# Twelve unread bf16 products in each of the second layer's last expert tiles

### Which function is being tuned?

```python
x = x + _L0_gnn_ref(_layernorm(x), adj, L0_gnn_h0, L0_gnn_y)
x = x + _L0_ffn_ref(_layernorm(x)[None], ...)[0]
x = x + _L1_gnn_ref(_layernorm(x), adj, adj, L1_gnn_weight, L1_gnn_bias)
x = x + _L1_ffn_ref(_layernorm(x)[None], ...)[0]

def _L1_ffn_ref(x, gate_w, gate_b, W1, b1, W2, b2):
    ...
    probs = jax.nn.softmax(xf @ gate_w + gate_b, axis=-1)
    top2_vals, top2_idx = jax.lax.top_k(probs, 2)
    ...
    def step(acc, params):
        w1, bb1, w2, bb2, we = params
        h = jax.nn.gelu(xf @ w1 + bb1, approximate=False)
        y = h @ w2 + bb2
        return (acc + we[:, None] * y, None)
```

### Which lines change?

In the second layer's `run_tiles`, PE does twelve products of two constant bf16 matrices of 128 x 128, `every` (all ones) and `upper` (a triangle of ones), into the first 128 columns of `abank`, after the next tile is turned in and before the two down parts of the present tile. They wait for no semaphore and signal none, and nothing reads what they write.

```diff
--- before.py
+++ after.py
@@ -831,6 +831,11 @@
                 if q >= 2:
                     tile_down_part(t, q - 2)
 
+        def keep_busy():
+
+            for i in range(12):
+                pe.matmul(abank[:, 0:P], every[:], upper[:], start=True, stop=True)
+
         def run_tiles(layer):
 
             last = (layer + 1) * TILES
@@ -842,6 +847,8 @@
                         tile_down_part(t, hb - 2)
                 if t + 1 < last and t % TILES != EARLY - 1:
                     turn_in(t + 1)
+                if layer == 1:
+                    keep_busy()
                 tile_down_part(t, hid - 2)
                 tile_down_part(t, hid - 1)
                 if t % TILES == EARLY - 1:
```

### Where does the old version spend its time?

One profiled execution on the slowest core, in us unless ns is written; L12 is line 12 of the kernel. 1 busy time (PEld: TensorE's weight loads), 2 busy tenths in 40 slices (PEclk: granted clock), 3 DMA queues, 4 the chain that ended last, 5 costly groups with the idle time before them and its releaser, 6 DMA issues.

```text
span 1546.1 us, 21817 instructions
## 1 busy us (share of the span) xinstructions
PE 1356.2 (88%) x6590; PEld 842.9 (55%) x6590; DVE 950.1 (61%) x2701; ACT 647.3 (42%) x1098; POOL 538.2 (35%) x490
## 2 busy tenths in 40 slices
PE   5998999999999999998699999999999999846670
PEld 2443444444544444456588887466666666735560
DVE  6875868686776767684423224777777777442334
ACT  2454443443444444444234444655555555312220
POOL 2102020211212020213545553255545565675562
PEclk9999999999999999999899999999999999987785
DMA  9689899797888787885376543888898888425445
GB/s 310 248 338 337 308 339 353 248 330 253 323 285 314 267 319 268 304 248 200 116 254 225 176 161 110 329 300 294 299 302 294 302 301 265 143 68 168 131 133 204
DMA packets 116593, 392.91 MB, mean 254 GB/s; under 512 B 19732, under 2 KB 45363, under 8 KB 87056
## 3 DMA queue, kind: packets, MB, share of 16 engines
q1 hardware_dynamic: 73408, 330.86, 61.9%
q10 hardware_dynamic: 30256, 37.08, 7.0%
q0 software_dynamic: 12832, 23.81, 4.3%
HBM read 337.38 MB, written 59.51 MB: 257 GB/s over the span
## 4 chain that ended last, share of the span: by engine, by line
PE 51%; issue 12%; DVE 11%; another core or an unknown queue 4%; POOL 4%; ACT 3%; DMA 3%; SPq 0%; DVEq 0%; POOLq 0%; ACTq 0%
PE agg L713 14%; PE d L807 8%; PE s L697 5%; PE d L761 4%; PE u L792 3%; POOL rows_scratch L1776 3%; PE u L794 2%; PE d L651 2%; DVE adj_over_wb L378 2%; PE agg L874 2%; PE d L771 2%; PE u L793 2%; PE agg L879 1%; ACT h L1077 1%
## 5 line engine op out<-in xcount | busy, mean ns | idle before, releaser
L713 PE MATMUL agg<-m,xn 128*128 128x512 f32 (+1 forms) x800 | 401.4, 588 | 0.0
L1537 DVE TENSOR_TENSOR m<-s,ring 128x512 f32<-128x512 f32 (+1 forms) x400 | 268.3, 676 | 176.7 <-PE s L697 116.7
L1041 ACT ACTIVATE mabs<-m 128x512 f32<-128x512 f32 (+1 forms) x400 | 243.1, 619 | 317.5 <-DVE m L1537 269.7
L697 PE MATMUL s<-ymov,ysta 128*128 128x512 f32 (+1 forms) x400 | 247.9, 623 | 40.0 <-DVE m L1537 19.4
L1785 POOL DMA_INDIRECT y_scratch<-yo,ids x216 | 211.5, 979 | 162.0 <-DVE yo L1428 83.1
L1776 POOL DMA_INDIRECT rows_scratch<-xrow,idx x160 | 186.1, 1163 | 176.1 <-DVE idx L1296 92.8
L713 PEld LDWEIGHTS agg<-m,xn 128*128 128x128 f32 x800 | 152.7, 191 | 64.7 <-issue 43.5
L697 PEld LDWEIGHTS s<-ymov,ysta 128*128 128x128 f32 x400 | 75.7, 191 | 194.5 <-issue 101.3
L1762 POOL TENSOR_TENSOR rstd<-vareps,mhalf 128x4 f32<-128x4 f32 x30 | 38.3, 1277 | 394.5 <-DVE vareps L1190 394.5
L378 DVE TENSOR_TENSOR adj_over_wb<-ring,adj_over_wb 128x512 fp32r<-128x512 f32 (+1 forms) x216 | 138.8, 673 | 46.5 <-ACT adj_over_wb L1141 42.3
L1141 ACT CAST adj_over_wb<-ring 128x512 fp32r<-128x512 f32 (+1 forms) x216 | 126.7, 608 | 54.6 <-PE agg L881 50.2
(11 more groups left out here) (242 smaller groups left out, 1988.1 us busy)
## 6 DMA issues: line engine op xcount, KB each, us to landing
ring<-in_adj_in SPq DMA_DIRECT2D x180, 1024.0 KB
ring<-in_adj_out SPq DMA_DIRECT2D x30, 1024.0 KB
wb<-blob_scratch SPq DMA_DIRECT2D x27, 834.0 KB
rows_scratch<-yo ACTq DMA_DIRECT2D x81, 260.0 KB, 6.6
stage<-in_adj_out SPq DMA_DIRECT2D x19, 1024.0 KB
ring<-in_adj_in SPq DMA_DIRECT2D x20, 784.0 KB
xt<-rows_scratch SPq DMA_DIRECT2D x54, 260.0 KB
wbz<-blob_scratch SPq DMA_DIRECT2D x27, 449.0 KB
```

The lines of the kernel that those rows point to most:

```text
L697: pe.matmul(sbank[s % 2][:, 0:n], ysta[:, s * P:(s + 1) * P], ymov[:, k % 2, 0:n], start=True, stop=True).then_inc(s_made, 1)
L713: pe.matmul(abank[:, 0:n], xn[:, b, :], m[:, b % M_BUFS, 0:n], start=b == 0, stop=b == NB - 1).then_inc(S["agg_blocks"], 1)
L1041: act.activation(mabs[:, b % ABS_BUFS, 0:width(k)], m[:, b % M_BUFS, 0:width(k)], ACT.Abs).then_inc(abs_made, 1)
L1537: dve.tensor_tensor(m[:, s % M_BUFS, 0:width(k)], sbank[s % 2][:, 0:width(k)], slot_part(LOAD_AT[k, l, False][0], s % LB, width(k)), ALU.m ...
```

### How fast was the old version?

| | |
|---|---|
| median of 3 runs | 1550.28 us (1545.5 to 1556.64) |
| profiled execution, its own time | 1548.94 us |
| span of its profile | 1546.1 us |
| PE busy | 1356.2 us (88%) |
| DVE / ACT / POOL busy | 950.1 / 647.3 / 538.2 us |
| mean granted clock of TensorE | 0.956 of full speed |

### What happened to the run time?

About level: a run takes 0.42% more time than it did.

The kernel with the change took 1557.89 us (median of 39 runs, 1551.39 to 1566.47), the kernel before, run beside it, 1551.29 us (median of 39): a ratio of 1.0042, 95% interval 1.003 to 1.0054. That is about 6.6 us more.

The account below looks back on a forecast made before the run. It took PE in the last tile loop as bound by its work, a low clock (about 18 us) and idle time, mostly waiting for GELU. Products +10 us, clock -6 us: +4 on 1550, so 1554 us predicted, between 1540 and 1566.

Parts of the forecast that it names:

- the products are on PE's path where PE does not wait: Last tile loop: products hidden in about 8 of 18 tiles where PE waits for GELU; down products start later in ten.
- about 1.0 us in ten tiles, 10 us in all: Last tile loop: twelve products cost 0.7 or 1.3 us a tile by clock, delaying ten tiles' down products: 10 us more.
- the clock gives 6 us back: Last tile loop: products shorten PE's idleness in stops; the clock still falls after most, saving a third of 18 us.
- the strongest way to the other side: Last tile loop: clock stays up throughout, 18 us come back, products add only 7: 1539 us; faster by over 1% had 0.06.
- the stops of GELU: Last tile loop: GELU held up in 8 stops of up to 6.8 us that no instruction of the profile explains.
- 18 at most: Last tile loop: the low clock costs about 18 us, over about 66 us of PE work at the full clock.

### Why was the prediction right about the side and the size, and wrong in two of its terms?

The change puts twelve products that nobody reads in front of the down products of each of the last 19 tiles. The forecast was 4 us more; 6.6 us were measured.

**The main cause.** The twelve products are all that differs, so the 6.6 us are theirs. They show in POOL's waits between its bursts of scatters: in the two profiled executions the stretch from the first burst of the loop to the last scatter grew by 8.3 us, and 7.6 of them are gaps of POOL (30.4 us before, 38.0 after). How twelve short products on PE make these gaps longer is only in part shown.

**Right where nothing stops: the products are on PE's path where PE does not wait.** The forecast had the products hidden in the tiles in which PE waits for GELU and paid in the others. With three of each tile's four scatters left out, PE hardly ever waited, and the twelve products made a tile take 4.31 us instead of 3.63: all of their 0.67 us was paid, and the kernel's span grew by 12.8 us (15.5 by the medians). With all scatters in place the balance fits as well: PE was busy 15.0 us more and idle 9.9 us less, and its loop grew by 5.1 us. But that each product is paid there isn't shown, and one run speaks against it: twelve products of four times the columns, 2.6 us a tile, left the loop as long (119.3 and 119.1 us) and cost 1.006 (1.0026 to 1.0094), where four times the price would be 1.017. In the chain that ended last the twelve narrow products stand in three of the 18 tiles, 2.6 us in all. Twice as many of them gave 1.008 against 1.0042, but with an interval from 1.0046 to 1.0113.

**Mis-sized: about 1.0 us in ten tiles, 10 us in all.** The mean price assumed much low clock. In tiles without a stop at the full clock it is 0.67 us, and nine of the loop's 18 tiles showed no idle PE after the change: 9 x 0.67 = 6.0 us, an estimate of the most that these tiles paid.

**Wrong: the clock gives 6 us back.** The granted clock in the loop did rise, from 0.81 to 0.86. But PE's old lines took 105.5 us of busy time after 106.3 before, so less than 1 us came back. What rose was the clock over the new products and the idle time, not over the old work: after most stops, six of seven, the down products still ran wholly or mostly at the low clock. One such group in the kernel after, from PE's timeline:

```profile
1501.60 3.62 PE L807 MATMUL d<-wbz,h 128*128 128x128 f32 x16 [2.10 <-ACT h L1084]
```

3.62 us against 2.0 at the full clock, and 3.65 in the kernel before. It takes more products to get the clock back: with 24 the old lines took 99.4 us, and with twelve of four times the columns 91.4, at a granted clock of 0.98. The last is what the forecast called the strongest way to the other side, the clock up throughout. It came, with about 15 us of busy time back, and that kernel was slower than the one before by 1.006: its products filled the time, and POOL's gaps were still there, 36.5 us.

The two wrong terms were 4 us and 5 us off in opposite directions. That the sum came within 3 us of the measured time is in part luck.

**Left out of the forecast: the stops belong to POOL.** The forecast took the stops of GELU, up to 6.8 us, as a thing of unknown origin that would stay as it was. With one scatter a tile instead of four they vanished: no wait of ACT or DVE for an unnamed releaser was left, a tile took 3.63 us instead of 6.3 (114.0 us for 18 tiles), and the kernel 1506.21 instead of 1560.76 us. So the loop's time can also be told by POOL: 90 us of scatters plus its gaps. In the cycle of a stop after eight scatters the gap is made of a release 1.5 us after the last scatter, two DVE operations and the start at POOL, 3.7 us, and PE's work is not in it: twelve products of 512 columns, with four times the columns, cost 1.006, not 1.017. Their number does count there when it is large: forty-eight narrow products, with the same columns, cost 1.0246, because PE got them at three in 1.4 us during a stop and the down products stood behind them.

**What stays open.** Whether the 6.6 us are in part a price of the twelve instructions and not of their PE time: three products with the same columns gave 1.0023, with an interval from 0.9997 to 1.0048 that holds both answers. Six of the kernel before's gaps at POOL were short, 1.4 to 2.2 us, and none after was: three followed bursts of only four scatters, and in three DVE went on by the end of the last scatter and not 1.5 us later. Why the products do away with both isn't shown, and each count rests on one profiled execution. And what in the scatters holds PE's instructions and its signals back wasn't tried by itself.

### What carries over to other kernels?

Work added to keep a clock up can be paid in full wherever its engine isn't waiting, as it was here once the stops were gone. Before adding it, look at which stretches at the low clock it would turn to the full one, and add up the busy time of the old lines rather than the mean clock to see whether it did. Then ask whether the loop is paced by that engine at all: here 15 us of busy time came back in one kernel and the kernel was no faster. When several engines stop together with no releaser that the profile names, look at what else runs until just before they start again: here the last scatter of a burst gave the cause away, and leaving three quarters of the loop's scatters out took 55 us away (their own work and the stops together), where the clock could by the forecast's estimate have given 18 at most. During such a stop, few large instructions ahead of the next needed one were much cheaper than many small ones (1.006 against 1.0246 with the same columns).

### What did the runs show of the hardware?

- While POOL issues indirect scatters back to back (0.97 us each, 0.30 apart), DVE and ACT sit idle, for up to 8 us, in front of results of PE that were long done. In the kernel after, DVE and ACT then start within 0.06 us of each other in six of the nine cases, 1.4 to 1.7 us after the end of the eighth scatter. In the kernel before only two of DVE's seven late starts look like that; in the others it starts at the last scatter's end (1432.11 after 1432.09) or before it. This holds even where PE is busy nearly all along (twelve products of 512 columns). With one scatter a tile it doesn't happen. What the profile shows as the scatter's end need not be the end of the transfer: the Trainium skill, page "Perfetto Trace Analysis", section "DMA Instruction — SWDGE (GPSIMD)", says that the profile ends such an instruction when its descriptors are written. The chain of this kernel agrees: its last scatter is shown from 1533.11 to 1534.08, and the transfer lasts until 1535.25, 1.17 us longer.
- In the same stops PE, with nothing to wait for, starts only some one to four small products per 0.7 us (with 48 products, three per 1.4 us in the stop shown), against one per 0.056 us otherwise.
- Twelve products of two constant matrices a tile bring the mean granted clock up from 0.81 to 0.86 without making the products after a stop faster; twelve of four times the columns bring it to 0.98, and then all sixteen-product down groups run in 2.0 us.
